# Squaring z two tiles behind the layer norm instead of one, in the node pass of a graph layer

**Profiler page.** One profiled execution on the slowest core, in us unless ns is written; L12 is line 12 of the kernel. 1 busy time (PEld: TensorE's weight loads), 2 busy tenths in 40 slices (PEclk: granted clock), 3 DMA queues, 4 the chain that ended last, 5 costly groups with the idle time before them and its releaser, 6 DMA issues. The chain is left out here.

```text
span 1341.6 us, 16634 instructions
## 1 busy us (share of the span) xinstructions
PE 1201.0 (90%) x5315; PEld 830.3 (62%) x5315; DVE 911.1 (68%) x2393; ACT 648.4 (48%) x1050; POOL 626.3 (47%) x509
## 2 busy tenths in 40 slices
PE   5978899999999968688854899999999999999998
PEld 1412477777788832122113788888888888888886
DVE  7576777767677627588868777776667777777632
ACT  3464656655566605577633444444444444444431
POOL 5798466767677532133243333343444333434310
PEclk9989999999999988899986999999999999999999
DMA  9999488877787649999823022223233222222111
GB/s 347 372 338 316 153 218 149 154 149 143 144 146 145 100 72 279 345 399 391 282 109 126 32 94 95 95 95 122 103 124 122 94 95 94 94 94 87 69 43 48
DMA packets 116222, 217.24 MB, mean 162 GB/s; under 512 B 14649, under 2 KB 19797, under 8 KB 116144
## 3 DMA queue, kind: packets, MB, share of 16 engines
q1 hardware_dynamic: 98224, 173.72, 37.0%
q0 software_dynamic: 17920, 42.61, 17.6%
HBM read 133.69 MB, written 82.62 MB: 161 GB/s over the span
## 5 line engine op out<-in xcount | busy, mean ns | idle before, releaser
L1707 POOL TENSOR_TENSOR hid_low<-work,hid_high 128x512 fp32r<-128x512 f32 (+1 forms) x80 | 108.0, 1350 | 365.8 <-ACT hid_high L1758 365.8
L468 POOL DMA_INDIRECT gsum<-arena,scatter_at x80 | 128.5, 1607 | 87.4 <-issue 87.4
L2009 PE MATMUL bank<-y_high,w_in_high 128*128 128x512 f32 (+1 forms) x400 | 160.2, 400 | 1.4 <-DVE y_low L1858 1.4
L2050 PE MATMUL bank<-w_out_high,hid_high 128*128 128x512 f32 (+1 forms) x395 | 157.5, 399 | 0.7 <-issue 0.7
L2009 PE MATMUL bank<-y_high,w_in_low 128*128 128x512 f32 (+1 forms) x400 | 156.9, 392 | 0.0
L2009 PE MATMUL bank<-y_low,w_in_high 128*128 128x512 f32 (+1 forms) x400 | 156.7, 392 | 0.0
L1008 PE MATMUL bank<-w_high,sum_high 128*128 128x512 f32 x320 | 125.4, 392 | 1.0 <-DVE w_low L826 1.0
L1008 PE MATMUL bank<-w_low,sum_high 128*128 128x512 f32 x320 | 125.6, 393 | 0.0
L1008 PE MATMUL bank<-w_high,sum_low 128*128 128x512 f32 x320 | 125.5, 392 | 0.0
L2050 PE MATMUL bank<-w_out_low,hid_high 128*128 128x512 f32 (+1 forms) x316 | 124.9, 395 | 0.0
L2050 PE MATMUL bank<-w_out_high,hid_low 128*128 128x512 f32 (+1 forms) x316 | 124.9, 395 | 0.0
(11 more groups left out here) (274 smaller groups left out, 2767.5 us busy)
## 6 DMA issues: line engine op xcount, KB each, us to landing
ring<-in_x SPq DMA_DIRECT2D x55, 1024.0 KB, 10.3
gsum<-zeros SPq DMA_DIRECT2D x20, 1056.0 KB, 13.7
sum_in<-gsum SPq DMA_DIRECT2D x19, 1056.0 KB, 8.6
out<-ring SPq DMA_DIRECT2D x19, 1024.0 KB, 4.3
ring<-zbuf SPq DMA_DIRECT2D x17, 1024.0 KB, 7.7
zbuf<-ring SPq DMA_DIRECT2D x15, 1024.0 KB, 6.7
dst_row<-in_dst SPq DMA_DIRECT2D x39, 128.0 KB, 4.3
zbuf<-z_late SPq DMA_DIRECT2D x2, 1024.0 KB, 11.9
```

Of the source, the lines that this page charges most:

```text
L468: nc.gpsimd.indirect_dma_start(gsum[:, :], bass.IndirectOffsetOnAxis(ap=scatter_at[:, j % 4, b:b + 1], axis=0), rows_out[:, j % 4, b, :], ...
L1707: nc.gpsimd.tensor_tensor(hid_low[:, s, c, 0:width], product[:, c % 2, 0:width], hid_high[:, s, c, 0:width], ALU.subtract).then_inc(hid_lo ...
L2009: last = nc.tensor.matmul(psum[:, 0:width], w[:, k, c * P:(c + 1) * P], m[:, s, k, 0:width], start=(k == 0 and m is y_high and w is w_in_h ...
L2050: last = nc.tensor.matmul(out_bank[tile % 2][0:n, :], m[:, s, k, at], w[:, k, :], start=(k == SH and m is hid_high), stop=(k == order[-1] ...
```

**Old kernel.**

| what | value |
|---|---|
| median of three runs | 1344.52 us (1344.38 to 1348.38) |
| the profiled execution | 1343.55 us, span 1341.6 us |
| busy over the span: PE / DVE / ACT / POOL | 90% / 68% / 48% / 47% |
| L1408 and L1412, z, first and last in the pass | about 505 and 687 us |
| L1303 POOL sum of squares | 39 times, 52.5 us, idle before it for ACT's square 131.2 us |
| L1335 ACT square of z | 79 times, 0.62 us each |

**Computes.**

```
h    = layernorm(x)                       # x: 10000 x 512, float32
agg  = segment_sum(batchnorm(h)[src], dst) / max(deg, 1)
conv = relu(agg @ W_conv + b_conv)        # only rows with edges have the shift of the batch norm
z    = conv + attention(h) + h            # attention is added to the first 64 rows
out  = x + batchnorm(z); out = out + experts(layernorm(out))
batchnorm(z) = (z - mean(z, 0)) * rsqrt(var(z, 0) + eps) * g + b
```

**Change tried.** ACT squares tile `tile - 2` of the group behind the layer norm of `tile`; the last two tiles of a group are squared behind the first two norms of the next one, and those of the last group after the loop. TensorE adds the square of tile 2 one group later, behind the bias products of the next group, and the square of tile 0 at the end of its group; the bias products stand directly behind the sum of z of tile 1.

```diff
             for tile in range(len(tiles)):
                 layernorm(i, tile)
-                if tile > 0:
-                    square(i, tile - 1)
+                if tile > 1:
+                    square(i, tile - 2)
                 elif i > 0:
-                    square(i - 1, len(tiles_of(i - 1)) - 1)
+                    square(i - 1, len(tiles_of(i - 1)) - 2 + tile)
                 if tile == 1 and i + 1 < NG:
                     transposed_flags(i + 1)
             split_high(i)
+        square(NG - 1, len(tiles) - 2)
         square(NG - 1, len(tiles) - 1)
...
                 add_z(i, tile)
-                if on_pool(tile):
-                    add_square(i, tile - 1)
-                if i + 1 < NG and tile == 1:
-                    for ahead in range(len(tiles_of(i + 1))):
-                        bias(i + 1, ahead)
-            if not on_pool(len(tiles) - 1):
-                add_square(i, len(tiles) - 1)
+                if tile == 1:
+                    if i + 1 < NG:
+                        for ahead in range(len(tiles_of(i + 1))):
+                            bias(i + 1, ahead)
+                    if i > 0:
+                        add_square(i - 1, 2)
+            add_square(i, 0)
+        if not on_pool(len(tiles) - 2):
+            add_square(NG - 1, len(tiles) - 2)
```

**After the run.** Change in run time: +0.57%.

| kernel | median, us | lowest to highest |
|---|---|---|
| before, runs beside it | 1345.76 | 1344.38 to 1348.38 |
| changed | 1353.59 | 1350.52 to 1356.39 |

The ratio is 1.0057, with a 95% interval from 1.0037 to 1.0076: the change makes the kernel slower by some 8 us. The forecast was 1338 us.

What follows compares the result with a forecast made beforehand. The prediction took the period of a ring of engines in the node pass as the bound, with transfers limiting the gain in the middle; 2.5 us there plus 4 us late made 6.5 us, 1338 us, 8 in 10 between 1331 and 1345.

Steps and rivals of the forecast that it cites:

- the engines hand work round a ring: Node pass: no engine is full; the period of work handed between engines sets the time, 8.38 us per group of four tiles.
- DVE's addition is held while GpSimd adds: Node pass: DVE's first addition takes 1.61 us beside 0.68, ending 0.55 us after GpSimd's sum of squares.
- ACT's wait for DVE's addition: Node pass, before ACT's square of tile 0: an idle time of 1.22 us that the change takes away.
- its wait for the flags: ACT in the node pass: this wait stays and grows, as the transposes still follow DVE; no size given.
- GpSimd's sum of tile 1: Node pass: it starts later, about when the addition of tile 3 has begun.
- the gain on that addition: DVE's last addition of a group, tile 3: some 0.3 of the 0.5 us goes.
- GpSimd's other sum: Node pass: it now falls on the addition of tile 1 and gives back about 0.2 us.
- the hold on the addition of tile 0: DVE's first addition of a group: the 0.93 us lost there goes.
- An unhindered group: Node pass: a group of four tiles free of these delays would take about 7.3 us.
- The transfers allow 2 to 3 us in the middle: Middle of the pass: transfers nearly full at 389 GB/s, about 400 reachable, so some 3% of 90 us can be gained.
- Late in the pass, 1 us in each of four groups: Late node pass, transfers at 272 GB/s, share 0.78: four groups can take the full gain, 4 us in the sum.
- The way in which it could be slower: Tile 3's sum on tile 1's addition delays more than the first addition gains: 0.2 us in 18 groups, 1348 us; slower 0.08.

**Why the prediction was wrong.**

The main cause: ACT's new order moves GpSimd's sum of the tile-1 squares onto DVE's subtraction for the experts' weights, `split_low`. That subtraction reads two inputs from SBUF and is held until GpSimd is done: 1.76 us instead of 0.68. DVE, made late, then meets GpSimd's next sum with its addition of the following group's tile 0, which takes 1.63 us. Stretches of the pass with the subtraction, each counted from the start of one group's work on DVE to the next, go from 8.4 to 9.6 us in the steady part, and the eight of them from 68.0 to 77.3 us in all; the kernel takes 1353.59 us against 1345.76 us. With nothing but the subtraction moved to where DVE idles, ahead of the addition of tile 2, the changed kernel took 1343.51 us, a ratio of 0.9973 to the kernel before, while the same move in the kernel before gave 0.9995.

Point by point:

- What bounds the pass. The prediction said that the engines hand work round a ring, and that DVE's addition is held while GpSimd adds. That was right. With GpSimd's sums cut to 8 of 512 columns, the rest unchanged, the kernel before fell to a ratio of 0.995 and the changed one to 0.9955.
- The Trainium skill states this rule on its page "SBUF — State Buffer", section "Who interferes with whom": a DVE instruction with two SBUF inputs contends with a GpSimd instruction that reads SBUF, and the one that comes second blocks until the first has finished. By that rule the subtraction is held as much as an addition is, and the aggregates, which have one input in a bank, are not. The trace agrees: 1.76 us for the subtraction and 0.70 us for each aggregate under such a sum.
- ACT's wait for DVE's addition was to go, and its wait for the flags to grow. Both came: from 530 to 690 us ACT's squares waited 25.1 us for DVE's additions before and not at all after, and its copies of the flags waited 29.0 us before and 63.4 us after.
- GpSimd's sum of tile 1 "starts later, about when the addition of tile 3 has begun". That was right (addition at 626.18, GpSimd at 626.64 us), and the addition was 0.69 us and no longer 1.17. This is the step at which the prediction failed, since it stopped there. It took the gain on that addition and did not ask which instruction of DVE comes next. In eight stretches that is the subtraction, and it lost 1.08 us where the addition gained 0.47. The group that the forecast was read from has no subtraction.
- GpSimd's other sum "now falls on the addition of tile 1", and the hold on the addition of tile 0, sized at 0.93 us, goes. In a group without the subtraction it was so: the addition of tile 0 took 0.69 us and that of tile 1 took 1.13, so 0.45 us went back and not 0.2. In the eight with the subtraction the size was wrong too: before, the addition of tile 0 took about 1.0 us in six of them and not 1.61, so only 0.3 us was to be had; and after, in six of the eight, it took 1.60 to 1.63 us.
- An unhindered group "would take about 7.3 us". Groups without the subtraction took 6.96 and 7.17 us where they took 8.08 and 8.38. The gain was there, 3.7 us in the four such stretches of the middle and the late part, and the eight with the subtraction lost 9.3.
- The transfers allow 2 to 3 us in the middle. The bound was right in kind: as soon as the holds were gone, by the subtraction moved or by GpSimd's sums cut short, groups settled at 7.9 us, and in the first case DVE waited for `sum_in` at 400 GB/s. It was a little too tight, as 8.38 to 7.92 us is 5% and not 3%. The changed kernel itself never came to it; it moved 368 GB/s from 590 to 640 us because its groups were longer. The slower rate is an effect: with the subtraction moved it was 400 GB/s in the same stretch.
- Late in the pass, 1 us in each of four groups. The last four stretches took 34.8 us before and 35.2 us after. The first three gained 1.45 us together, though two of DVE's one-input instructions were now held in them (1.31 us against 0.49, 1.50 against 0.41). The last one lost 1.87: the addition of the attention's rows was held (1.64 us against 0.68), and the short tile's addition waited 2.78 us for its norm where it had waited 1.44.
- The way in which it could be slower was named as GpSimd's sum of tile 3 on the addition of tile 1. The time was lost to GpSimd's sums, but on other instructions, and more of it: 1353.59 us and not 1348.

TensorE's new order plays no part in the measured time of the whole change that the intervals would show. ACT's part alone gave a ratio of 1.0051 and TensorE's alone 1.0039, so the two do not add up to 1.0057. TensorE's part alone makes ACT idle 1.27 us a group for a buffer of squares, which the whole change spares. It also puts GpSimd's sum of the tile-3 squares onto the small instruction that opens each group's work on DVE, 1.25 us instead of 0.16. Why that kernel is slower by as much as 5 us was not settled.

**What to carry to other kernels.**

Where GpSimd and DVE both read SBUF, moving work of a third engine moves GpSimd's windows over DVE's stream. Lay the whole stream of DVE beside the new windows, in every kind of group, and see which instructions come to stand under one, those with two SBUF inputs and here also `tensor_scalar` with one; the best place for such a window is over instructions that read a bank, or over a wait. A held instruction shows as a long duration and not as a wait: compare the durations of the same shape, and look for ends that follow GpSimd's end by a fixed time.

**What was not expected of the hardware.**

- The hold has a sharp edge. Wherever an addition or subtraction of 512 columns was held in the two kernels, it ended 0.53 to 0.56 us after GpSimd's sum (628.55 after 628.00, 631.41 after 630.87). The subtraction of 640 columns ended 0.68 or 0.69 us after it.
- Instructions with one input were held as well. The maximum over 128x4 elements that opens `degrees` takes 0.16 us, and took 1.14 us when it stood under a sum of GpSimd (from 619.15 us, GpSimd until 620.27 us, in the changed kernel with the subtraction moved). In the changed kernel itself three `tensor_scalar` instructions of 128x512 took 1.50, 1.31 and 1.50 us where they took 0.48, 0.49 and 0.41 before.
- GpSimd's sum can be the one that takes longer. Late in the pass of the changed kernel it took 1.78 us when it started 0.03 us after an addition of z (678.43 after 678.40), and 2.01 us when it started 0.21 us before one (683.58 before 683.79), where 1.27 is usual; both additions kept to 0.67 us.
- An earlier start of the held instruction brought nothing. In the kernel before, with the subtraction taken from in front of the addition of tile 0, that addition took 1.62 us instead of 1.01, and the group was 8.38 us either way.
